# Scores, maxima and subtraction by PSUM bank, and batch 1's low part of U through a product with minus the identity

## What was changed

Scores are computed one PSUM bank after the other, with a semaphore count for each bank; for tiles 0 and 1 VectorE takes maxima and subtracts by bank as well, in a new early order of VectorE, ScalarE and GpSimd; in steps 1 to 4 GpSimd scales the probabilities ahead of the second layer norm; tile 0's attention product takes its parts in another order. For batch 1, U stays in PSUM: after ScalarE has copied the high part, TensorE adds minus the identity times the high part to the bank (in step 3), and ScalarE copies what is left as the low part. The whole copies and three subtractions of batch 1 on GpSimd and VectorE go away.

```diff
+LOW_FIRST = ((0, 0), (1, 0), (0, 1))
...
+            nc.gpsimd.tensor_scalar(minus_ident[:, :], ident[:, :], -1.0, 1.0, ALU.mult, ALU.mult).then_inc(consts, 1)
...
-                pool.wait_ge(u_copied, 1 if b == 0 else 2 + n)
+                pool.wait_ge(u_copied, 1)
...
-                    pool.wait_ge(u_low_pool, 2)
+                    pool.wait_ge(u_low_act, 1)
...
             rstd_first(0, 2)
             a1_parts(0)
-            rstd_first(2, 4)
             bias_parts()
             softmax_scale(0)
+            u_low(0, 1)
             bias_rows(0)
-            u_low(0, 1)
+            rstd_first(2, 4)
             hidden_bias()
 
             for s in range(TILES):
+                if 1 <= s <= 4:
+                    softmax_scale(s + 1)
                 if live(s - 1):
                     normalise_second(s - 1)
 
-                if live(s + 2):
+                if live(s + 2) and not 1 <= s <= 4:
                     softmax_scale(s + 1)
                 if s == 0:
                     a1_parts(1)
                 if s % 2 == 1 and s < TILES - 4:
                     rstd_first(s + 3, s + 5)
-                if s == 1:
+                if s == 2:
                     output_bias()
-                if s in (2, 3):
-                    u_low(1, s - 2)
                 if s == 6:
                     bias_rows(1)
...
-                act.wait_ge(centered, T + 1)
+                act.wait_ge(centered, 2 * T + 2)
...
+            def u_low_copy(n):
+
+                act.wait_ge(u_rest, n + 1)
+                nc.scalar.copy(u_of(1, n, 1), u_banks[1, n]).then_inc(u_low_act, 1)
...
-            def round_weights(w_in, w_sb, w_q, done):
+            def round_weights(w_in, w_sb, w_q, done, halves=(0, 1)):
                 act.wait_ge(w_in, 16)
                 src, dst = w_sb[:, :, :].rearrange("p a b -> p (a b)"), w_q[:, :, :].rearrange("p a b -> p (a b)")
-                for h in range(2):
+                for h in halves:
...
             minus_centred(2)
-            minus_centred(3)
             act.wait_ge(v_psum, 2)
             nc.scalar.copy(values_of(1), values_psum(1)).then_inc(v23_ready, 1)
+            exponentials(0)
             xT_copy(2)
-            exponentials(0)
+            minus_centred(3)
             u_copy(0, 0)
             u_copy(0, 1)
             u_copy_whole(0, 1)
...
             nc.scalar.activation(tg[:, :], g_sb[:, :], ACT.Tanh).then_inc(tg_ready, 1)
 
             for s in range(TILES):
+                if s == 0:
+                    pT_copy(0)
+                    xT_copy(3)
                 if live(s + 1):
                     exponentials(s + 1)
-                pT_copy(s)
-                if live(s + 3):
+                if s > 0:
+                    pT_copy(s)
+                if s > 0 and live(s + 3):
                     xT_copy(s + 3)
 
                 if s in (3, 4):
...
                 if s >= 4:
                     hidden_round(s - 4, 1)
                 if s == 2:
-                    for n in range(2):
+                    for n in range(3):
                         u_copy(1, n)
-                        u_copy_whole(1, n)
+                    round_weights(w2_in, w2_sb, w2q, w2_rounded, (0,))
                 if s == 3:
-                    u_copy(1, 2)
-                    round_weights(w2_in, w2_sb, w2q, w2_rounded)
+                    for n in range(3):
+                        u_low_copy(n)
+                    round_weights(w2_in, w2_sb, w2q, w2_rounded, (1,))
...
-            def center(T):
-                i = T % 2
-                dve.wait_ge(scores_ready, T + 1)
-                nc.vector.tensor_reduce(mx[:, i, :].rearrange("p (a h) -> p a h", a=2), sc_v, AX.X,
-                                        ALU.max).then_inc(max_ready, 1)
-                dve.wait_ge(max_ready, T + 1)
+            def maxima(T, banks):
+
+                i, h = T % 2, slice(H // 2 * banks[0], H // 2 * banks[-1] + H // 2)
+                dve.wait_ge(scores_ready, 2 * T + banks[-1] + 1)
+                nc.vector.tensor_reduce(mx[:, i, h].rearrange("p (a h) -> p a h", a=len(banks)),
+                                        sc_v[:, banks[0]:banks[-1] + 1, :, :], AX.X, ALU.max).then_inc(max_ready, len(banks))
+
+            def subtract_maxima(T, banks):
+                i, h = T % 2, slice(H // 2 * banks[0], H // 2 * banks[-1] + H // 2)
+                dve.wait_ge(max_ready, 2 * T + banks[-1] + 1)
                 if T >= 2:
                     dve.wait_ge(pT_psum, T - 1)
-                nc.vector.tensor_tensor(probs_v(T).rearrange("p (a h) m -> p a h m", a=2), sc_v,
-                                        mx[:, i, :].rearrange("p (a h) -> p a h", a=2).unsqueeze(3)
-                                        .to_broadcast([P, 2, H // 2, M]), ALU.subtract).then_inc(centered, 1)
+                nc.vector.tensor_tensor(probs_v(T)[:, h, :].rearrange("p (a h) m -> p a h m", a=len(banks)),
+                                        sc_v[:, banks[0]:banks[-1] + 1, :, :],
+                                        mx[:, i, h].rearrange("p (a h) -> p a h", a=len(banks)).unsqueeze(3)
+                                        .to_broadcast([P, len(banks), H // 2, M]), ALU.subtract).then_inc(centered, len(banks))
+
+            def center(T, banks=(0, 1)):
+                maxima(T, banks)
+                subtract_maxima(T, banks)
...
-            stats_first(2, 4)
-            center(0)
+            stats_first(2, 3)
+            center(0, (0,))
+            center(0, (1,))
+            stats_first(3, 5)
+            denominators(0)
             rowsT_low(2)
-            stats_first(4, 5)
-            denominators(0)
             u_low(0, 0)
-            center(1)
+            center(1, (0,))
+            center(1, (1,))
+            probsT_low(0)
+            denominators(1)
             u_low(0, 2)
-            stats_first(5, 6)
+            rowsT_low(3)
             dve.wait_ge(tg_ready, 1)
 
             for s in range(TILES):
                 if live(s - 1):
                     residual(s - 1)
                     stats_second(s - 1)
-                if live(s + 1):
-                    denominators(s + 1)
-                probsT_low(s)
-                if live(s + 3):
-                    rowsT_low(s + 3)
-                if s == 4:
-                    u_low(1, 2)
+                if s > 0:
+                    if live(s + 1):
+                        denominators(s + 1)
+                    probsT_low(s)
+                    if live(s + 3):
+                        rowsT_low(s + 3)
                 if live(s - 6):
                     result(s - 6)
                 if 1 <= s and live(s + 5):
                     stats_first(s + 5, s + 6)
                 if live(s + 2):
                     center(s + 2)
+                if s == 0:
+                    stats_first(5, 6)
...
+                start, stop = not two or j % 2 == 0, not two or j % 2 == 1
+                if b == 1:
+
+                    start = start and col == 0
                 return nc.tensor.matmul(u_banks[b, bank][row:row + WIN, col:col + D], vz[rows, b, j, at:at + WIN],
-                                        wo_sb[rows, j, :], start=not two or j % 2 == 0, stop=not two or j % 2 == 1,
+                                        wo_sb[rows, j, :], start=start, stop=stop, skip_group_check=b == 1,
                                         tile_position=(HD * q, row))
...
+            def subtract_high(bank, high, done):
+
+                cols = high.shape[-1]
+                nc.tensor.matmul(bank[:, 0:cols], minus_ident[:, :], high, start=False, stop=True,
+                                 skip_group_check=True).then_inc(done, 1)
+
+            def output_weights_rest():
+                pe.wait_ge(consts, 4)
+                for n in range(3):
+                    pe.wait_ge(u_high, 4 + n)
+                    subtract_high(u_banks[1, n], u_of(1, n, 0), u_rest)
...
             def scores(T):
                 pe.wait_ge(xT_high, T + 1)
-                if T >= 1:
-                    pe.wait_ge(centered, T)
                 if T == TB:
                     pe.wait_ge(a1_high, DK)
                     pe.wait_ge(a1_low, DK)
-                for p, q in PARTS:
-                    if q == 1 and T == 0:
-                        pe.wait_ge(a_ready, len(a_units))
-                    if p == 1:
-                        pe.wait_ge(xT_ready, T + 1)
-                    for c in range(DK):
-                        for a in range(2):
+                for a in range(2):
+
+                    if T >= 1:
+                        pe.wait_ge(centered, 2 * T - 1 + a)
+                    for p, q in PARTS:
+                        if q == 1 and T == 0:
+                            pe.wait_ge(a_ready, len(a_units))
+                        if p == 1:
+                            pe.wait_ge(xT_ready, T + 1)
+                        for c in range(DK):
```

(23 more changed lines are left out.)

## The computation

```python
x = x + tanh(g_xattn[0]) * xattn(layernorm(x), ctx, Wq, Wk, Wv, Wo, bo)
x = x + tanh(g_ffn[0]) * ffn(layernorm(x), w1, b1, w2, b2)

def xattn(x, ctx, ...):        # x (2, 1024, 256), ctx (2, 77, 256), 8 heads of 64
    q, k, v = x @ Wq, ctx @ Wk, ctx @ Wv          # split into heads
    attn = softmax(q @ k.T * 64 ** -0.5)
    return (attn @ v) @ Wo + bo

def ffn(x, w1, b1, w2, b2):    # 256 -> 1024 -> 256, all operands rounded to 8-bit fixed point
    return q8(relu(q8(q8(x) @ q8(w1).T + q8(b1)))) @ q8(w2).T + q8(b2)
```

## Baseline

| | |
|---|---|
| median time | 119.43 us (119.08 to 119.78, 2 runs) |
| the profiled execution | 119.19 us, its span 117.4 us |
| TensorE matmul busy | 111.5 us (95%) |
| VectorE busy | 97.7 us (83%) |
| GpSimd busy | 89.1 us (76%) |
| ScalarE busy | 76.3 us (65%) |
| granted TensorE clock | 1.0 of full speed |
| chain that ended last, by engine | TensorE 54%, GpSimd 22%, VectorE 14% |

### Profiler output for the unedited kernel

The page is one execution under the profiler, slowest core; times in us unless marked ns, Lnnn a source line. Parts: engine busy times, 40 slices in busy tenths (PEclk is TensorE's granted clock), DMA queues, the critical chain, the costliest instruction groups (busy, mean ns, idle before and its releaser), DMA issues.

```text
span 117.4 us, 2898 instructions
## 1 busy us (share of the span) xinstructions
PE 111.5 (95%) x1012; PEld 102.2 (87%) x1012; DVE 97.7 (83%) x223; ACT 76.3 (65%) x169; POOL 89.1 (76%) x161
## 2 busy tenths in 40 slices
PE   7899996999999999999999999999999999999990
PEld 2499975998798999988999999999999999897880
DVE  3039798999999999989999999999797979648982
ACT  3138775968779894997667575758483829458420
POOL 4003768588896988899989978996899999989720
PEclk9999999999999999999999999999999999999999
DMA  3996799400000000000020002000200020020105
GB/s 89 348 382 218 272 361 399 181 0 8 0 3 6 3 0 0 0 6 0 0 83 12 0 0 89 0 8 0 89 0 0 8 89 0 0 85 13 59 30 179
DMA packets 5712, 8.87 MB, mean 76 GB/s; under 512 B 1191, under 2 KB 2242, under 8 KB 5698
## 3 DMA queue, kind: packets, MB, share of 16 engines
q1 hardware_dynamic: 5466, 8.34, 19.7%
q10 hardware_dynamic: 232, 0.34, 0.8%
HBM read 6.59 MB, written 2.10 MB: 74 GB/s over the span
## 4 chain that ended last, share of the span: by engine, by line
PE 54%; POOL 22%; DVE 14%; issue 4%; DMA 3%; ACT 1%; SPq 0%; POOLq 0%; DVEq 0%; ACTq 0%
PE sc_ps L841 15%; PE of_ps L878 12%; PE h_ps L910 7%; POOL hid L362 5%; POOL x_sb L383 5%; PE of_ps L925 4%; POOL probs L300 4%; DMA wk_sb<-in_L_xattn_Wk_dram 3%; POOL rstd L310 3%; POOL yq L316 3%; DVE probs L614 3%; PE tr_ps L853 3%; DVE mx L609 3%; DVE den L621 2%; DVE pT L650 2%
## 5 line engine op out<-in xcount | busy, mean ns | idle before, releaser
L841 PE MATMUL sc_ps<-a_sb,xT 128*128 128x308 f32 x192 | 31.1, 311 | 0.7 <-DVE probs L614 0.7
L878 PE MATMUL of_ps<-u_sb,pT 128*128 128x256 f32 x240 | 30.9, 281 | 0.1
L878 PEld LDWEIGHTS of_ps<-u_sb,pT 128*128 128x128 f32 x240 | 29.5, 188 | 0.3 <-issue 0.3
L841 PEld LDWEIGHTS sc_ps<-a_sb,xT 128*128 128x128 f32 x192 | 27.4, 188 | 1.4 <-issue 1.2
L438 ACT ACTIVATE probs<-probs,rstd 128x616 f32<-128x616 f32 x16 | 13.1, 818 | 22.9 <-DVE probs L614 22.9
L481 ACT ACTIVATE hid_q<-h_ps,b1z 128x256 int8<-128x256 f32 x58 | 24.6, 495 | 3.6 <-PE h_ps L910 3.6
L300 POOL TENSOR_TENSOR probs<-probs,rden 128x616 f32<-128x616 f32 x16 | 19.5, 1221 | 2.0 <-DVE rden L624 2.0
L362 POOL CAST hid<-hid_q 128x512 bf16<-128x512 int8 x27 | 15.8, 611 | 2.0 <-ACT hid_q L481 2.0
L910 PE MATMUL h_ps<-x2T,w1T 128*128 128x256 bf16 x128 | 16.7, 274 | 0.0
L609 DVE TENSOR_REDUCE mx<-sc_ps 128x8 f32<-128x616 f32 x16 | 12.6, 787 | 2.8 <-PE sc_ps L841 2.7
L614 DVE TENSOR_TENSOR probs<-sc_ps,mx 128x616 f32<-128x616 f32 x16 | 12.8, 800 | 0.5
(11 more groups left out here) (124 smaller groups left out, 175.9 us busy)
## 6 DMA issues: line engine op xcount, KB each, us to landing
w_sb<-in_L_ffn_w_dram SPq DMA_DIRECT2D x2, 1024.0 KB, 11.5
out_dram<-x_sb SPq DMA_DIRECT2D x7, 256.0 KB, 2.0
x_sb<-in_x_dram SPq DMA_DIRECT2D x4, 256.0 KB, 6.2
x_sb<-in_x_dram SPq DMA_DIRECT2D x1, 1024.0 KB, 11.3
wq_sb<-in_L_xattn_Wq_dram SPq DMA_DIRECT2D x1, 512.0 KB, 5.0
wv_sb<-in_L_xattn_Wv_dram SPq DMA_DIRECT2D x1, 512.0 KB, 6.0
wo_sb<-in_L_xattn_Wo_dram SPq DMA_DIRECT2D x1, 512.0 KB, 7.0
wk_sb<-in_L_xattn_Wk_dram SPq DMA_DIRECT2D x1, 256.0 KB, 4.1
```

The costliest lines, as they stand in the source:

```text
L841: ins = nc.tensor.matmul(sc_ps[:, a, 0:HALF], xT[:, T % 2, p, c, :], a_sb[:, q, T // TB, c, HALF * a:HALF * a + HALF], start=first, stop=last)
L878: ins = nc.tensor.matmul(attn_ps, pT[:, T % 2, p, P * c:P * c + P], u_sb[:, q, MC * (T // TB) + c, :], start=first, stop=last)
```

## Expected

VectorE sets the pace to about 36 us, then TensorE without a gap. From 119.43 us, 0.45 us of gain and 0.1 us of cost gave about 119.1 us; likeliest 119.0 us, range 118.0 to 119.9 us.

## On the chip

Change in run time: +0.77%.

| | before | after |
|---|---|---|
| median | 119.51 us (25 runs) | 120.44 us (26 runs) |
| ratio, with its 95% interval | | 1.0077 [1.0057, 1.0097] |
| the profiled execution | 119.19 us, span 117.4 us | 121.64 us, span 119.8 us |

The account below looks back on a forecast made before the run.

Parts of the forecast that it names:

- all its work before the residual at 35.10 us stays: VectorE in the early steps: its work is unchanged, so only idle time of 0.52 us and 0.34 us can be won.
- 0.3 to 0.5 us of gain at the residual: VectorE's residual at 35.10 us: gain left from at most some 0.7 us after part returns as new idle time.
- TensorE's full stretch: From about 36 us TensorE has no gap, 9.99 us busy in 10; it opens with the transpose at 35.73 us.
- The early start by bank: VectorE's maxima of tile 0 can start about 0.9 us before 14.20 us, those of tile 1 likewise before 18.76 us.
- The split of the operations: VectorE, tiles 0 and 1: four split operations add perhaps 0.25 us.
- two new idle times: Tile 0's low part of the probabilities waits for ScalarE's copy; tile 1's denominators wait for a later ScalarE exponential.
- help to hide the products: GpSimd's scale ahead of the normalisation, with the earlier start, should hide most of some 0.65 us of products.
- The products with minus the identity: TensorE, in the step with 0.24 us to spare: 1,280 added columns, some 0.65 us, charged at 0.1 us.
- the strongest way to slower: TensorE leaves the early steps no sooner and the whole 0.65 us lands on its full stretch: 120.1 us; slower: 0.02.
- the relief of GpSimd and VectorE: GpSimd loses two subtractions of 1.30 us, VectorE one, in a stretch that TensorE bounds: no gain.

## Afterwards

### Why the prediction was wrong

The change cost 0.93 us (120.44 against 119.51 us), and three parts of its new order cost it: the place of one tile's statistics on VectorE, semaphores raised by two, and GpSimd's order in steps 1 to 4. With these three undone and everything else of the change in place the time was 0.9997 [0.9971, 1.0022] of that before. Where a trace is read below, times are counted from one VectorE instruction that all kernels have, the last low part of batch 0's folded weights. By such traces 0.58 us of the loss had arisen when the last two results were computed; 0.3 us more stood behind the last store, and stayed there with the three parts undone, where the last results came 0.54 us earlier than before.

**The failed step: "all its work before the residual at 35.10 us stays", and 0.3 to 0.5 us of gain at the residual.** The forecast took VectorE's work as unmoved and priced only its idle time. The amount of work did stay; its place did not. The diff moved the statistics of tile 5 (0.42 + 0.18 us) from idle time to a place right ahead of tile 0's residual, in VectorE's saturated stretch. The maxima of tile 2, ahead of them, came 0.45 us earlier than before; tile 0's residual, behind them, 0.16 us later, and tile 2's, the one at 35.10 us, 0.28 us later. Of the three parts this one gave back the most when undone alone: with that one move undone in the changed kernel tile 0's residual came 0.38 us earlier than before, and the ratio to before fell from 1.0077 [1.0057, 1.0097] to 1.0028 [1.0001, 1.0056], 0.6 us of the 0.93 us lost. That it outweighs the semaphore counts is not shown, as their intervals overlap.

**What bounds the kernel: right for the kernel before, too narrow for the one after.** The forecast was that VectorE sets the pace to about 36 us and TensorE after that, without a gap, so that only the start of TensorE's full stretch counts. The transpose that opens the stretch moved 0.27 us later. But the last results moved 0.58 us, since a gap opened in step 6, and another 0.3 us came behind the last store.

**The early start by bank: there, with no gain measured at the end.** The forecast gave the maxima of tile 0 about 0.9 us, with no more than 0.7 us to be won in all. They came 0.74 us earlier, those of tile 1 0.41 us. The split of the operations was charged with 0.25 us and took 0.5 us (0.25 us for each of the two tiles). Of the two new idle times that the forecast named, one is there: VectorE waits 0.41 us ahead of tile 0's low part of the probabilities; at tile 1's denominators it does not wait. The early start and the scores by bank are all that the kernel with the three parts undone has in addition to the kernel with batch 1's low part by the products alone, and these two took 0.9997 [0.9971, 1.0022] and 0.9994 [0.9964, 1.0023] times the time before. Intervals of that width could hide the 0.24 us by which the first is ahead at the last results in the traces.

**A cost that the forecast left out: the semaphore counts.** From tile 2 on the maximum and the subtraction raise their semaphores by two. In the trace 0.09 us then stand between the two operations instead of 0.03 us, and each VectorE step takes some 5.15 us instead of 5.09. With increments by one the changed kernel took 1.0039 [1.0012, 1.0065] times the time before; with increments by two and nothing else the kernel before took 1.0060 [1.0036, 1.0084] times it. There the trace adds an idle time of 0.29 us of unknown cause, so only 0.07 us a step is shown as the price of the increment itself. The Trainium skill, Trainium Kernel Development and Optimization, section Key Constraints, says that compute semaphores must increment by 1; this case differs: the kernels ran with increments by two, which cost time, so the measurement decides.

**GpSimd's order: a help in the early steps, and a cost in step 6 that the forecast left out.** The forecast let the scale ahead of the second layer norm help to hide the products. In step 4 the scale waits 0.94 us for denominators, the norm waits behind it, and in step 6 TensorE waits for GpSimd: 0.35 us without a product from 46 to 58 us, against 0.09 us before. With the old order put back in the changed kernel TensorE is busy 11.90 us there instead of 11.65 us, and the last results come 0.44 us earlier in the trace; the timed ratio, 1.0064 [1.0034, 1.0093], can't be told from 1.0077. But with the old order TensorE waits about 0.5 us for GpSimd's scale of tile 2 (0.52 us with the three parts undone), and the changed kernel has no such wait. What the three parts give back alone (0.6, 0.45 and 0.16 us by the times) is more than the 0.96 us that they give back together, so they overlap.

**The products with minus the identity: right on their size, and mostly on their hiding.** Some 0.65 us was forecast, with 0.1 us charged. In the changed kernel they held TensorE for 0.72 us, and the next transpose started 0.14 us after the end of the residual that it needs, as before: they cost nothing at that place. With the U change alone (batch 1's low part by these products, all else as before) the transpose started 0.41 us after the residual's end, 0.26 us more than before, and the ratio was 0.9994 [0.9964, 1.0023]. So the strongest way to slower that the forecast named, the products landing whole on the full stretch (120.1 us), did not happen; the time went above it all the same. The U change does have a cost that the forecast left out: a closing step behind the last store of 0.5 us against 0.2 us. In the trace with the U change alone this is made up for by last results that come 0.30 us earlier than before. The forecast saw no gain in the relief of GpSimd and VectorE; whether that relief gave the 0.30 us was not tried apart.

**A gain at the residual need not reach TensorE.** With the three parts undone tile 0's residual came 0.43 us earlier than before, but the scores of tile 5 came 0.07 us later. In that trace TensorE is late: it has waited 0.52 us for GpSimd's scale, in the old order, and then has the products to do. With only the statistics put back, and so GpSimd's new order, the scores of tile 5 came 0.24 us earlier than before, products and all. These readings are from one trace each; GpSimd's new order in the first steps and its old one in step 4, or the early order without the products, was not run.

### What to carry to other kernels

When a diff reorders an engine that is saturated, list every operation with its old and its new place, and price each move out of an idle time as if it were new work: 0.6 us of statistics took back here all that the early start had won. Raise a semaphore by one where the next operation of the same engine waits for it. And where an in-order engine gets an operation moved forward, ask in which step its input comes late, as all that stands behind it waits too.

### What the runs showed of the hardware

- An increment by two of a semaphore, waited for by the engine's next operation, puts 0.06 us more between the two (0.09 against 0.03 us on VectorE). The page counts 2,916 instructions for the kernel before with these increments and 2,898 for it as it was, with the same counts of the engines' busy instructions: 18 more that no engine counts as busy, for 16 tiles.
- Maximum and subtraction of tile 0 split by bank run for 1.89 us from first start to last end (14.97 to 16.86 us) where they ran for 1.64 us in one piece (14.20 to 15.84 us): a maximum of 308 columns takes 0.48 us and one of 616 columns 0.80 us. The split costs 0.25 us a tile.
- The closing step of the program was 0.3 us longer in every kernel with the U change. Its cause is open.
- The first four key products took 1.36 us in the profiled execution of after and 0.76 us in that of before, with the granted clock at 1.00 in both, and the first twelve, up to the start of the next product, 3.03 us (5.19 to 8.22 us) against 1.54 us (5.40 to 6.94 us). That is most of the 1.5 us by which this profile begins late, and not the change's: the traces of the four kernels that undo a part of the change reach the common instruction at 10.92 to 11.96 us, and that of before at 11.48 us.
